# Gates and first inputs in halves, dummy products from a constant, a new order of work, and a first pick from rounded part and rest

## The chip, the cores and the metric

One Trainium2 chip, of which the kernel uses one core. The metric is the device time of one execution in microseconds. TensorE multiplies, VectorE, ScalarE and POOL (GpSimd) do elementwise work and sums, SP only issues DMAs; ScalarE issues DMAs too, on a queue of its own.

## The reference

The input `x` has 32 batches of 32 rows of 256 features, the condition `q` is 32 x 128. Two layers are added to `x` in turn:

```
qe0 = relu(q @ W3_0 + b3_0)
x1  = x + relu(((32 * x + sum_rows(x)) * qe0) @ W2_0 + b2_0)

qe1 = relu(q @ W3_1 + b3_1)
h[i, j] = relu(((x1[i] + x1[j]) * qe1) @ W1 + b1)      for all rows i, j of a batch
x2  = sum_j h[i, j]
out = x1 + relu(x2 @ W2_1 + b2_1)
```

## The kernel before, in words

**Tiling.** The batches are cut into 4 groups of 8 batches, 256 rows each. In transposed layout a group is a tile of 128 partitions (features) by 2 halves `k` of 256 columns (rows), so a step for group `g` and half `k` handles 128 x 256 values.

**Layer 0.** The gates `qe` come from four small products, two per layer (`gates` on TensorE, L621), whose bias and relu ScalarE applies (`gates`, L303). VectorE sums the rows of each batch (`summed`), POOL multiplies `x` by the gate (`gated`), VectorE combines (`mixed`; for the first half of group 0 `first_mixed` and `first_gated`) into `zT`. TensorE multiplies by the weights (`lin0_first`, `lin0_half`), and `layer0` on VectorE adds `x` plus bias, which ScalarE prepared (`shifted`), and gives `x1`. `gated1` multiplies by the gate of layer 1 and gives `uT`.

**Layer 1, two ways.** Since the pair (i, j) equals (j, i), only the 496 pairs of distinct rows are formed. Group 0 (`OWN`) does it in transposed layout: `own1_half` on TensorE, `own_rows` on ScalarE gives `aT`, POOL forms all 32 x 32 sums of a batch half in `pair(n)` (16 of them, in 8 slots), VectorE sums absolute values in `add_up(n)`; relu(a) is got from a and |a|, with `own_total`, `own_linear` and `own_sum` for the linear part. Groups 1 to 3 do it on TensorE: `lin1_half` and `rows` give `a2`, a row-major tile; `pair_sums(k)` for k = 0 to 11 (four chunks for each of three groups) adds two rows for each of 124 pairs by a product with a 0/0.5 matrix, in four strips of 32 rows into four PSUM banks `z_ps`; I call this a pick below. All picks but the first use two terms, `high` (a2 rounded by ScalarE, `high_part`) and `low` (the rest, by POOL, `low_part`), with the rounded matrix `pick_r`; the first uses `a2` itself and `pick_sb`. The relu of each strip is a `cut`, on ScalarE or VectorE as the table `ON_VECTOR` says (12 of 48 on VectorE), and `sum_pairs(k)` sums the pairs by a second 0/1 product. `with_self` adds the pair (i, i), `turns` transposes, `turned` copies, `lin2_half`, `lin2_own`, `lin2_end` multiply by the last weights, and `layer1` gives the output `y`.

**Order.** Each engine runs a list that is written out by hand, at the end of its block; there are no loops at run time. The engines wait for one another by semaphores. TensorE's list begins with dummy products (`warm`) on a tile `warm_sb` that POOL fills first:

```
pe.wait_ge(s_warm, 1)
warm(8)
warm(3, P)
gates(0)
warm(2)
gates(1)
warm(1)
lin0_first(0)
```

Two DMA queues bring the inputs: on SP q_sb up to the weights of the layer 0 gates (149 KB), then two weights, b1, the pick matrix, the gather matrix, the identity and the last weight; on ScalarE x of group 0, the layer 1 part of q_sb, and x of groups 1 to 3.

Of the kernel before, what the change touches and what calls it, by code (L numbers as in the profile page):

```python
# [11 lines left out]
P = 128  # L12
# [23 lines left out]
AT_W3 = AT_B1 + KD  # L36
Q0 = AT_W3 + D
# [3 lines left out]
ON_VECTOR = [(0,), (1,), (3,), (), (0, 1), (3,), (2,), (), (2, 3), (1,), (1,), (3,)]  # L41
# [12 lines left out]
def build(nc, xT, q_pack, b1, w_lin, ident_m, pick_m, gather_m, outT):  # L54
    ctx = ExitStack()
    with ctx:
# [44 lines left out]
        warm_sb = sb("warm_sb", [P, W], BF16)  # L101
# [12 lines left out]
        s_q = [sem(f"s_q{layer}") for layer in range(2)]  # L114
# [7 lines left out]
        s_warm = sem("s_warm")  # L122
# [70 lines left out]
        def gates_ps(layer):  # L193
            return (end_ps, turn_ps)[layer]
# [18 lines left out]
        lin_end = [z_ps[2], z_ps[3]]  # L213
# [4 lines left out]
        def _(sp):  # L218
# [21 lines left out]
        def _(pool):  # L240
            def gated(g, k=None):
                at = slice(0, KD) if k is None else slice(k, k + 1)
                pool.wait_ge(s_x[g], 16)
                pool.wait_ge(s_qe, 1)
                nc.gpsimd.tensor_tensor(by_batch(xq[:, g, :])[:, at], by_batch(x_sb[:, g, :])[:, at],  # L245
                                        gate(0, g)[:, at], ALU.mult).then_inc(s_xq[g], KD if k is None else 1)

            def gated1(g):
                pool.wait_ge(s_x1[g], KD)
                pool.wait_ge(s_qe, 2)  # L250
# [25 lines left out]
            nc.gpsimd.memset(warm_sb[:, :], 1.0).then_inc(s_warm, 1)  # L276
            gated(0, 1)
            gated(1)
            gated(2)
            gated(3)  # L280
# [3 lines left out]
            for n in range(2, 5):  # L284
                pair(n)
            gated1(3)
            pair(5)
            low_part(2)
            for n in range(6, 11):
                pair(n)  # L290
            low_part(3)
            for n in range(11, UNITS):
                pair(n)
# [3 lines left out]
        def _(act):  # L297
            act.dma_start(x_sb[:, 0, :], xT[:, 0, :]).then_inc(s_x[0], 16)
            act.dma_start(q_sb[:, Q0:], q_pack[:, Q0:]).then_inc(s_q[1], 16)
            for g in (1, 2, 3):  # L300
                act.dma_start(x_sb[:, g, :], xT[:, g, :]).then_inc(s_x[g], 16)

            def gates(layer):  # L303

                act.wait_ge(s_qe_ps, layer + 1)
                if layer == 1:
                    act.wait_ge(s_cols, 3)
                for k in range(KD):
                    bias = q_sb[:, AT_B3 + k:AT_B3 + k + 1] if layer == 0 else twice_b3[:, k:k + 1]
                    last = nc.scalar.activation(qe[:, layer, k, :], gates_ps(layer)[:, k * P:k * P + BATCHES],  # L310
                                                ACT.Relu, bias=bias, scale=1.0 + layer)
                last.then_inc(s_qe, 1)

            def shifted(g, k):
                act.wait_ge(s_x[g], 16)
# [18 lines left out]
            def cut(k, *strips):  # L334
                for s in strips:
                    assert on_scalar(k, s)
                    act.wait_ge(s_z, STRIPS * k + s + 1)
                    if k >= RING:
                        act.wait_ge(s_sum, k - RING + 1)
                    nc.scalar.activation(h[:, k % RING * STRIPS + s, :], z_ps[s][:, :],  # L340
                                         ACT.Relu).then_inc(s_h_act, 1)
# [8 lines left out]


            act.wait_ge(s_warm, 1)
            nc.scalar.activation(first_act[:, :], warm_sb[:, 0:1], ACT.Relu)
            gates(0)
            shifted(0, 0)
            shifted(0, 1)
            gates(1)
            shifted(1, 0)
            shifted(1, 1)
            shifted(2, 0)  # L360
            shifted(2, 1)
            shifted1(0, 0)
            own_rows(0)
            shifted(3, 0)
            shifted(3, 1)
            act.wait_ge(s_pick, 16)
            nc.scalar.copy(pick_r[:, :, :], pick_sb[:, :, :]).then_inc(s_pick_r, 1)
            high_part(1)
            cut(0, 1, 2)
            own_rows(1)  # L370
            cut(0, 3)
            shifted1(0, 1)
            cut(1, 0, 2, 3)
            cut(2, 0, 1, 2)
            shifted1(1, 0)
            shifted1(1, 1)
            high_part(2)
            cut(3, 0, 1, 2, 3)
            shifted1(2, 0)
            cut(4, 2, 3)  # L380
            cut(5, 0, 1, 2)
            turned(1)
            high_part(3)
            cut(6, 0, 1, 3)
            shifted1(2, 1)
            cut(7, 0, 1, 2, 3)
            cut(8, 0, 1)
            shifted1(3, 0)
            cut(9, 0, 2, 3)
            turned(2)  # L390
            cut(10, 0, 2, 3)
            shifted1(3, 1)
            cut(11, 0, 1, 2)
            turned_end(0)
# [3 lines left out]
        def _(dve):  # L398
# [95 lines left out]
            def cut(k, *strips):  # L494
                for s in strips:
                    assert not on_scalar(k, s)
                    dve.wait_ge(s_z, STRIPS * k + s + 1)
                    if k >= RING:
                        dve.wait_ge(s_sum, k - RING + 1)
                    nc.vector.tensor_scalar(h[:, k % RING * STRIPS + s, :], z_ps[s][:, :], 0.0, None,  # L500
                                            ALU.max).then_inc(s_h_dve, 1)
# [54 lines left out]
            gated_sum(2)  # L556
            layer0(1, 1)
            gated1(1, 0)
            gated1(1, 1)
            summed(3)  # L560
            mixed(2)
            gated_sum(3)
            mixed(3)
            rows(1)
            add_up(0)
            layer0(2, 0)
            layer0(2, 1)
# [308 lines left out]
```

## Time and profile before

| | |
|---|---|
| median of 3 runs | 60.63 us (60.34 to 60.8) |
| profiled execution | 60.83 us, its span 59.0 us |
| TensorE busy | 53.7 us (91%), 331 products |
| VectorE busy | 46.5 us (79%) |
| ScalarE busy | 32.5 us (55%) |
| POOL busy | 39.8 us (67%) |
| mean granted TensorE clock | 0.992 |
| share of the chain of waits | TensorE 83%, DMA 9%, VectorE 2% |

The span runs from the first to the last instruction; the execution's time has 1.83 us more around it. The chain of waits is followed back from the last instruction, at each step to what released it, so its shares say which engine the end hangs on. A float32 product is two records in the trace, so "x16" on a line of `lin0` is eight products. TensorE's records overlap: the busy time of a group is a little longer than the distance to the start of the next.

### The profile page before, as it was taken

To read this page: it belongs to the slowest core of one execution; us is meant where nothing else is said; L and a number is where in the kernel's file an instruction comes from. 1 tells how busy PE (TensorE), PEld (TensorE's weight loads), DVE (VectorE), ACT (ScalarE), POOL (GpSimd) and SP (SyncE) were. 2 spreads that over 40 slices of the span, in tenths; PEclk is the share of its full clock that TensorE was granted. 3 is DMA by queue.
4 is the path that set the end of the run, shared out by engine and by line. 5 is a ranking of instruction groups with operands and counts; after the bars stand their busy time and mean duration, and the time that the engine had idled before them with its cause. 6 is when DMAs were issued, how large, how long until landed. Compare 5 with 4: busy or idle time off the path is not lost.

```text
span 59.0 us, 993 instructions
## 1 busy us (share of the span) xinstructions
PE 53.7 (91%) x331; PEld 29.7 (50%) x331; DVE 46.5 (79%) x80; ACT 32.5 (55%) x68; POOL 39.8 (67%) x30
## 2 busy tenths in 40 slices
PE   1995999998999999999999999999999999999800
PEld 0232787884883866242373333527163255289700
DVE  0000869899989949989997999999899998998630
ACT  0081169323822875569994498978769758104000
POOL 4000077900999999999599999999999999300000
PEclk9999999999999999999999999999999999999996
DMA  0589999300000000000000000000004000000572
GB/s 0 88 195 352 335 364 350 108 0 0 0 0 0 0 0 0 17 0 0 0 0 0 0 6 0 0 0 11 0 0 178 0 0 0 0 0 0 214 243 77
DMA packets 3236, 3.74 MB, mean 63 GB/s; under 512 B 288, under 2 KB 2208, under 8 KB 3232
## 3 DMA queue, kind: packets, MB, share of 16 engines
q1 hardware_dynamic: 2512, 2.51, 12.9%
q10 hardware_dynamic: 720, 1.18, 6.7%
q8 instruction: 2, 0.03, 0.2%
q14 instruction: 2, 0.02, 0.1%
HBM read 2.64 MB, written 1.05 MB: 63 GB/s over the span
## 4 chain that ended last, share of the span: by engine, by line
PE 83%; DMA 9%; DVE 2%; issue 1%; DVEq 1%
PE sum_ps L717 20%; PE z_ps L632 10%; PE z_ps L698 10%; PE turn_ps L632 9%; DMA q_sb<-q_pack_in 9%; PE lin_ps L632 7%; PE end_ps L671 7%; PE z_ps L702 4%; PE lin_ps L671 4%; PE lin_ps L619 2%; PE end_ps L626 2%; PE turn_ps L723 2%; PE z_ps L695 2%; PE end_ps L632 1%; PE turn_ps L626 1%
## 5 line engine op out<-in xcount | busy, mean ns | idle before, releaser
L271 POOL TENSOR_TENSOR pairs<-aT 128x1024 f32<-128x1024 f32 x16 | 30.1, 1916 | 2.9 <-ACT aT L327 2.9
L340 ACT ACTIVATE h<-z_ps 128x512 f32<-128x512 f32 x36 | 19.0, 598 | 7.9 <-PE z_ps L702 6.5
L470 DVE TENSOR_REDUCE pair_sum<-pairs 128x32 f32<-128x1024 f32 x16 | 18.8, 1208 | 0.0
L717 PE MATMUL sum_ps<-h,gather_sb 128*32 128x512 f32 x96 | 12.6, 604 | 0.0
L500 DVE TENSOR_SCALAR h<-z_ps 128x512 f32<-128x512 f32 x12 | 8.0, 684 | 1.2 <-PE z_ps L702 1.2
L245 POOL TENSOR_TENSOR xq<-x_sb,qe 128x512 f32<-128x512 f32 (+1 forms) x4 | 3.7, 941 | 6.8 <-ACT qe L310 6.4
L619 PE MATMUL lin_ps<-warm_sb 128*128 128x512 bf16 (+1 forms) x15 | 6.0, 549 | 1.3 <-POOL warm_sb L276 1.3
L698 PE MATMUL z_ps<-high,pick_r 32*128 32x512 f32 x44 | 6.5, 496 | 0.0
L698 PEld LDWEIGHTS z_ps<-high,pick_r 32*128 32x128 f32 x44 | 2.7, 181 | 6.4 <-ACT h L340 4.2
L702 PE MATMUL z_ps<-low,pick_r 32*128 32x512 f32 x44 | 5.2, 398 | 0.0
L534 DVE TENSOR_SCALAR neg_b<-q_sb 128x4 f32<-128x4 f32 x1 | 0.2, 170 | 5.8 <-DMA q_sb<-q_pack_in 5.8
L322 ACT ACTIVATE x1b<-x,q_sb 128x256 f32<-128x256 f32 x8 | 4.0, 517 | 0.9 <-DVE x L445 0.9
L632 PE MATMUL z_ps<-zT,wl_sb 128*128 128x256 f32 x16 | 4.3, 430 | 0.0
L263 POOL TENSOR_TENSOR low<-a,high 128x512 fp32r<-128x512 f32 x3 | 3.8, 1282 | 0.6 <-ACT high L332 0.6
L717 PEld LDWEIGHTS sum_ps<-h,gather_sb 128*32 128x32 f32 x96 | 2.1, 108 | 4.2 <-issue 2.7
L671 PE MATMUL end_ps<-wl_sb,uT 128*128 128x256 f32 x16 | 4.0, 390 | 0.2 <-DVE uT L452 0.2
L632 PEld LDWEIGHTS z_ps<-zT,wl_sb 128*128 128x128 f32 x16 | 3.7, 230 | 0.7
L671 PEld LDWEIGHTS end_ps<-wl_sb,uT 128*128 128x128 f32 x16 | 2.9, 189 | 1.9 <-issue 1.5
L619 PEld LDWEIGHTS lin_ps<-warm_sb 128*128 128x128 bf16 x15 | 2.0, 140 | 3.6 <-issue 2.2
L632 PE MATMUL turn_ps<-zT,wl_sb 128*128 128x256 f32 x16 | 3.8, 379 | 0.0
L632 PE MATMUL lin_ps<-x2T,wl_sb 128*128 128x256 f32 x12 | 3.6, 405 | 0.0
L316 ACT ACTIVATE xb<-x_sb,q_sb 128x256 f32<-128x256 f32 x8 | 3.5, 502 | 0.0
(64 smaller groups left out, 67.0 us busy)
## 6 DMA issues: line engine op xcount, KB each, us to landing
x_sb<-xT_in ACTq DMA_DIRECT2D x4, 256.0 KB, 7.0
wl_sb<-w_lin_in SPq DMA_DIRECT2D x3, 256.0 KB, 7.3
outT<-y SPq DMA_DIRECT2D x3, 256.0 KB, 2.3
pick_sb<-pick_in SPq DMA_DIRECT2D x1, 256.0 KB, 8.4
outT<-y SPq DMA_DIRECT2D x2, 128.0 KB, 2.2
q_sb<-q_pack_in SPq DMA_DIRECT2D x1, 149.0 KB, 5.0
q_sb<-q_pack_in ACTq DMA_DIRECT2D x1, 128.0 KB, 4.9
b_sb<-b_in SPq DMA_DIRECT2D x1, 128.0 KB, 8.2
```

The costliest lines, as they stand in the source:

```text
L263: nc.gpsimd.tensor_tensor(low[:, g, :], a2[:, g, :], high[:, g, :], ALU.subtract).then_inc(s_low[g], 1)
L271: nc.gpsimd.tensor_tensor(pairs[:, n % SLOTS, :, :], rows.unsqueeze(2).to_broadcast([P, N, N]), rows.unsqueeze(1).to_broadcast([P, N, N]), ...
L322: nc.scalar.activation(half(x1b, g, k), half(x1, g, k), ACT.Identity, bias=q_sb[:, at:at + 1]).then_inc(s_x1b[g], 1)
L340: nc.scalar.activation(h[:, k % RING * STRIPS + s, :], z_ps[s][:, :], ACT.Relu).then_inc(s_h_act, 1)
L470: nc.vector.tensor_reduce(pair_sum[:, n * N:(n + 1) * N], pairs[:, n % SLOTS, :, :], mybir.AxisListType.X, ALU.add, apply_absolute_value=T ...
L500: nc.vector.tensor_scalar(h[:, k % RING * STRIPS + s, :], z_ps[s][:, :], 0.0, None, ALU.max).then_inc(s_h_dve, 1)
L619: nc.tensor.matmul(lin_ps[:, 0:width], warm_sb[:, 0:P], warm_sb[:, 0:width], start=True, stop=True)
L632: mm = nc.tensor.matmul(out, wl_sb[:, n, k, k_out * P:(k_out + 1) * P], rhs[:, k, :], start=(k == 0), stop=(k == KD - 1))
L671: mm = nc.tensor.matmul(lin1_ps(g)[:, t * D:(t + 1) * D], uT[:, g, (k * PER + t) * P:(k * PER + t + 1) * P], wl_sb[:, 1, k, :], start=(k = ...
L698: nc.tensor.matmul(z_ps[s][:, :], pick_r[at, c, :], high[at, g, :], start=True, stop=False)
L702: nc.tensor.matmul(z_ps[s][:, :], pick_r[at, c, :], low[at, g, :], start=False, stop=True).then_inc(s_z, 1)
L717: mm = nc.tensor.matmul(sum_ps[s * N:(s + 1) * N, :], gather_sb[:, c, :], h[:, k % RING * STRIPS + s, :], start=(c == 0), stop=(c == CHUNK ...
```

## The change

- The dummy products read a constant instead of `warm_sb`; the memset and its semaphore go, and ScalarE's first activation reads a constant too. Before `gates(0)` there are 9 wide and 6 narrow dummies (before 8 and 3), behind it 4 narrow and one wide. The dummies between and behind the layer 1 gates and before `lin1_half(1, 0)` go.
- q_sb's layer 0 part comes in two halves, the first on SP, the second on ScalarE's queue; x of group 0 in two halves, likewise. Behind them SP has weight 0, x of group 2, b1, pick, gather, identity, weight 2; ScalarE has the layer 1 part of q_sb, x of group 1, weight 1, x of group 3.
- The layer 0 gates have a semaphore value and a PSUM bank for each half. `gates(1)` on TensorE moves behind `lin0_first(0)`.
- VectorE sums x of group 0 in two halves, and prepares the small columns only after `first_mixed`.
- The first pick is made as the others, from `high`, `low` and `pick_r`, and waits for `low_part(1)`.
- `own1_half(1)` moves ahead of `lin1_half(1, 0)`; `lin1_half(3, 1)` behind `pair_sums(6)`; `turns(1)`, `lin2_half(1, .)` and `lin2_half(2, 0)` move by a step. The lists of the other engines get a new order and `ON_VECTOR` another choice of strips, again 12.
- The last product's halves get banks of their own, `(z_ps[2], z_ps[3])` and `(sum_ps, z_ps[0])`, and a semaphore step each.

```diff
-ON_VECTOR = [(0,), (1,), (3,), (), (0, 1), (3,), (2,), (), (2, 3), (1,), (1,), (3,)]
+ON_VECTOR = [(3,), (1,), (1,), (), (0, 3), (1,), (2,), (1,), (2,), (3,), (0,), (3,)]
...
-        lin_end = [z_ps[2], z_ps[3]]
+        lin_end = [(z_ps[2], z_ps[3]), (sum_ps, z_ps[0])]
...
# SP
-            sp.dma_start(q_sb[:, 0:Q0], q_pack[:, 0:Q0]).then_inc(s_q[0], 16)
+            sp.dma_start(q_sb[:, 0:Q_HALF], q_pack[:, 0:Q_HALF]).then_inc(s_q[0], 16)
+            sp.dma_start(x_sb[:, 0, 0:GR], xT[:, 0, 0:GR]).then_inc(s_x[0], 16)
             weight(0)
-            weight(1)
+            sp.dma_start(x_sb[:, 2, :], xT[:, 2, :]).then_inc(s_x[2], 16)
...
# POOL
             gated(1)
+            gated(3)
             gated(2)
-            gated(3)
             pair(0)
             pair(1)
             low_part(1)
...
# ScalarE
-            act.dma_start(x_sb[:, 0, :], xT[:, 0, :]).then_inc(s_x[0], 16)
-            act.dma_start(q_sb[:, Q0:], q_pack[:, Q0:]).then_inc(s_q[1], 16)
-            for g in (1, 2, 3):
-                act.dma_start(x_sb[:, g, :], xT[:, g, :]).then_inc(s_x[g], 16)
+            act.dma_start(q_sb[:, Q_HALF:Q0], q_pack[:, Q_HALF:Q0]).then_inc(s_q[1], 16)
+            act.dma_start(x_sb[:, 0, GR:], xT[:, 0, GR:]).then_inc(s_x0b, 16)
+            act.dma_start(q_sb[:, Q0:], q_pack[:, Q0:]).then_inc(s_q[2], 16)
+            act.dma_start(x_sb[:, 1, :], xT[:, 1, :]).then_inc(s_x[1], 16)
+            act.dma_start(wl_sb[:, 1, :, :], w_lin[1].rearrange("(k p) e -> p k e", p=P)).then_inc(s_wl[1], 16)
+            act.dma_start(x_sb[:, 3, :], xT[:, 3, :]).then_inc(s_x[3], 16)
...
+            first()
+            shifted(0, 0)
             gates(0)
+            shifted(1, 0)
             shifted(0, 1)
+            shifted(1, 1)
             gates(1)
...
             shifted(2, 0)
+            shifted1(1, 0)
             own_rows(0)
...
# VectorE
+            summed0(0)
+            summed0(1)
             first_mixed()
+            columns()
             first_gated()
             gated_sum(0)
             mixed(0, 1)
             summed(1)
             gated_sum(1)
+            mixed(1)
+            layer0(0, 0)
             gate_copy()
...
# TensorE
-                    nc.tensor.matmul(lin_ps[:, 0:width], warm_sb[:, 0:P], warm_sb[:, 0:width], start=True, stop=True)
+                    nc.tensor.matmul(lin_ps[:, 0:width], nc.const_aps.tensor(1.0, (P, P), BF16),
+                                     nc.const_aps.tensor(1.0, (P, width), BF16), start=True, stop=True)
...
-                pe.wait_ge(s_q[layer], 16)
...
+                    pe.wait_ge(s_q[KD if layer else k], 16)
...
                 if k == 0:
-                    pe.wait_ge(s_pick, 16)
                     pe.wait_ge(s_x1[OWN], KD)
                     pe.wait_ge(s_x1[1], KD)
-                    pe.wait_ge(s_a2[1], 1)
-                if k == 1:
                     pe.wait_ge(s_pick_r, 1)
-                    pe.wait_ge(s_low[1], 1)
-                if c == 0 and k > 0:
+                if c == 0:
                     pe.wait_ge(s_low[g], 1)
...
-            pe.wait_ge(s_warm, 1)
-            warm(8)
-            warm(3, P)
+            warm(9)
+            warm(6, P)
             gates(0)
-            warm(2)
-            gates(1)
+            warm(4, P)
             warm(1)
             lin0_first(0)
+            gates(1)
             lin0_first(1)
             lin0_half(1, 0)
             lin0_half(1, 1)
             own1_half(0)
-            warm(1)
+            own1_half(1)
             lin1_half(1, 0)
             lin1_half(1, 1)
             lin0_half(2, 0)
             lin0_half(2, 1)
             pair_sums(0)
-            own1_half(1)
...
             lin1_half(3, 0)
-            lin1_half(3, 1)
             pair_sums(4)
             sum_pairs(3)
             pair_sums(5)
+            turns(1)
             sum_pairs(4)
-            turns(1)
             pair_sums(6)
+            lin1_half(3, 1)
             sum_pairs(5)
+            pair_sums(7)
             lin2_half(1, 0)
-            pair_sums(7)
             sum_pairs(6)
-            lin2_half(1, 1)
             pair_sums(8)
             sum_pairs(7)
+            lin2_half(1, 1)
             pair_sums(9)
             turns(2)
             sum_pairs(8)
             pair_sums(10)
+            lin2_half(2, 0)
             sum_pairs(9)
-            lin2_half(2, 0)
```

## Rows read from the trace of the kernel before

**Rows 1.** The page: busy us and share by engine; GB/s in 40 slices.
```profile
PE 53.7 (91%) x331; PEld 29.7 (50%) x331; DVE 46.5 (79%) x80; ACT 32.5 (55%) x68; POOL 39.8 (67%) x30
...
GB/s 0 88 195 352 335 364 350 108 0 0 0 0 0 0 0 0 17 0 0 0 0 0 0 6 0 0 0 11 0 0 178 0 0 0 0 0 0 214 243 77
```

**Rows 2.** The chain of waits, its start: start us, us, what.
```profile
5.83 1.22 PE end_ps L626 x4
7.05 0.85 PE lin_ps L619 x2
7.91 0.85 PE turn_ps L626 x4
```

**Rows 3.** TensorE in order of time: start us, us, line, output and inputs, count.
```profile
1.31 3.91 PE L619 MATMUL lin_ps<-warm_sb 128*128 128x512 bf16 x11 [1.31 <-POOL warm_sb L276]
...
8.98 1.71 PE L632 MATMUL z_ps<-zT,wl_sb 128*128 128x256 f32 x4
...
10.26 3.02 PE L632 MATMUL z_ps<-zT,wl_sb 128*128 128x256 f32 x13
...
13.11 1.03 PE L632 MATMUL turn_ps<-uT,wl_sb 128*128 128x256 f32 x4
```

**Rows 4.** DMA issues: queue, count, KB, us to landing; the last, L301, min/median/max.
```profile
x_sb<-xT_in ACTq DMA_DIRECT2D x1, 256.0 KB, 4.9
q_sb<-q_pack_in SPq DMA_DIRECT2D x1, 149.0 KB, 5.0
q_sb<-q_pack_in ACTq DMA_DIRECT2D x1, 128.0 KB, 4.9
...
DMA to landing us min/median/max: 6.6/7.5/8.0
```

**Rows 5.** VectorE, ScalarE and POOL in order of time, 6 to 13 us.
```profile
6.03 0.69 DVE L401 TENSOR_REDUCE sum_ps<-x_sb 128x16 f32<-128x512 f32 x1
...
7.67 0.42 DVE L426 TENSOR_TENSOR zT<-sum_ps,qe 128x256 f32<-128x256 f32 x1 [0.49 <-ACT qe L310]
...
9.76 0.69 DVE L435 SCALAR_TENSOR_TENSOR zT<-xq,sum_ps 128x512 f32<-128x512 f32 x1
...
11.22 0.87 DVE L445 SCALAR_TENSOR_TENSOR x<-z_ps,neg_b,xb 128x256 f32<-128x256 f32 x2 [0.17 <-issue]
12.02 0.74 DVE L452 SCALAR_TENSOR_TENSOR uT<-x,sum_ps 128x256 f32<-128x256 f32 x2
...
7.09 0.47 ACT L310 ACTIVATE qe<-end_ps,q_sb 128x32 f32<-128x32 f32 x2 [2.38 <-PE end_ps L626]
...
9.73 2.06 POOL L245 TENSOR_TENSOR xq<-x_sb,qe 128x512 f32<-128x512 f32 x2 [0.31 <-DMA x_sb<-xT_in]
```

**Rows 6.** POOL's first pairs and rest; the first two picks in the chain.
```profile
14.73 3.77 POOL L271 TENSOR_TENSOR pairs<-aT 128x1024 f32<-128x1024 f32 x2 [2.94 <-ACT aT L327]
18.46 1.27 POOL L263 TENSOR_TENSOR low<-a,high 128x512 fp32r<-128x512 f32 x1
...
18.29 1.07 PE z_ps L695 x8
...
22.15 0.44 PE z_ps L698 x4
22.59 0.23 PE z_ps L702 x3
```

**Rows 7.** A pick that waits, in the chain; four relus of one pick on ScalarE.
```profile
32.87 0.87 PE z_ps L698 x4
...
28.65 2.05 ACT L340 ACTIVATE h<-z_ps 128x512 f32<-128x512 f32 x4
```

**Rows 8.** The end: the last VectorE pair in order of time, and in the chain.
```profile
55.93 0.61 DVE L527 SCALAR_TENSOR_TENSOR y<-z_ps,neg_b,x1b 128x128 f32<-128x128 f32 x2 [0.28 <-PE z_ps L632]
...
55.93 0.35 DVE y L527
```

**Rows 9.** Last microsecond: us, PE busy, PEclk (granted clock), DMA share, GB/s.
```profile
58.00:59.00 1.00, 0.00 (x0) 0.57 0.00 1
```

More of the change, by code:

```diff
@@ L113, in build @@
         s_x = per_group("s_x_in")
-        s_q = [sem(f"s_q{layer}") for layer in range(2)]
+        s_q = [sem(f"s_q{part}") for part in range(3)]
+        s_x0b = sem("s_x0b")
         s_wl = [sem(f"s_wl{n}") for n in range(3)]
@@ L283, in _ @@
             low_part(1)
-            for n in range(2, 5):
-                pair(n)
+            pair(2)
+            pair(3)
+            pair(4)
+            pair(5)
             gated1(3)
-            pair(5)
             low_part(2)
-            for n in range(6, 11):
-                pair(n)
+            pair(6)
+            pair(7)
+            pair(8)
+            pair(9)
             low_part(3)
-            for n in range(11, UNITS):
-                pair(n)
+            pair(10)
+            pair(11)
+            pair(12)
+            pair(13)
+            pair(14)
+            pair(15)
             own_sum(0)
@@ L332, in high_part, with cut @@
                 nc.scalar.copy(high[:, g, :], a2[:, g, :]).then_inc(s_high[g], 1)
[L334 to L341, printed above, removed]
+            def cut(k, s):
+                assert on_scalar(k, s)
+                act.wait_ge(s_z, STRIPS * k + s + 1)
+                if k >= RING:
+                    act.wait_ge(s_sum, k - RING + 1)
+                nc.scalar.activation(h[:, k % RING * STRIPS + s, :], z_ps[s][:, :], ACT.Relu).then_inc(s_h_act, 1)
             def turned(g):
@@ L349, in turned_end, with first, pick_parts @@
                 nc.scalar.copy(rows_of(x2T, LAST, t), by_half(turn_end[t][:, 0:D])).then_inc(s_x2T[LAST], 1)
-            act.wait_ge(s_warm, 1)
-            nc.scalar.activation(first_act[:, :], warm_sb[:, 0:1], ACT.Relu)
+            def first():
+                nc.scalar.activation(first_act[:, :], nc.const_aps.tensor(1.0, (P, 1), F32), ACT.Relu)
+            def pick_parts():
+                act.wait_ge(s_pick, 16)
+                nc.scalar.copy(pick_r[:, :, :], pick_sb[:, :, :]).then_inc(s_pick_r, 1)
@@ L367, in _ @@
-            nc.scalar.copy(pick_r[:, :, :], pick_sb[:, :, :]).then_inc(s_pick_r, 1)
+            pick_parts()
             high_part(1)
-            cut(0, 1, 2)
-            own_rows(1)
-            cut(0, 3)
-            shifted1(0, 1)
[L373 to L391, printed above, removed]
+            cut(0, 0)
+            cut(0, 1)
+            cut(0, 2)
+            shifted1(2, 0)
+            shifted1(2, 1)
+            cut(1, 0)
+            cut(1, 2)
+            cut(1, 3)
+            cut(2, 0)
+            cut(2, 2)
+            cut(2, 3)
@@ new lines, in _ @@
+            high_part(2)
+            cut(3, 0)
+            cut(3, 1)
+            cut(3, 2)
+            cut(3, 3)
+            cut(4, 1)
+            cut(4, 2)
+            cut(5, 0)
+            cut(5, 2)
+            cut(5, 3)
+            turned(1)
+            shifted1(3, 0)
+            cut(6, 0)
+            cut(6, 1)
+            cut(6, 3)
+            high_part(3)
+            cut(7, 0)
+            cut(7, 2)
+            cut(7, 3)
+            shifted1(1, 1)
+            cut(8, 0)
+            cut(8, 1)
@@ L392, in _ @@
+            cut(8, 3)
+            cut(9, 0)
+            cut(9, 1)
+            cut(9, 2)
+            turned(2)
+            cut(10, 1)
+            cut(10, 2)
+            shifted1(0, 1)
+            cut(10, 3)
+            cut(11, 0)
+            cut(11, 1)
+            cut(11, 2)
+            turned_end(0)
             shifted1(3, 1)
-            cut(11, 0, 1, 2)
-            turned_end(0)
             turned_end(1)
@@ L492, in own_sum, with cut @@
                                         ALU.add).then_inc(s_x2T[OWN], 1)
[L494 to L501, printed above, removed]
+            def cut(k, s):
+                assert not on_scalar(k, s)
+                dve.wait_ge(s_z, STRIPS * k + s + 1)
+                if k >= RING:
+                    dve.wait_ge(s_sum, k - RING + 1)
+                nc.vector.tensor_scalar(h[:, k % RING * STRIPS + s, :], z_ps[s][:, :], 0.0, None,
+                                        ALU.max).then_inc(s_h_dve, 1)
             def with_self(g):
@@ L555, in _ @@
             layer0(1, 0)
-            gated_sum(2)
             layer0(1, 1)
@@ L559, in _ @@
             gated1(1, 1)
+            summed(2)
+            gated_sum(2)
+            mixed(2)
             summed(3)
-            mixed(2)
+            rows(1)
             gated_sum(3)
             mixed(3)
-            rows(1)
-            add_up(0)
             layer0(2, 0)
```

148 lines of the change are left out of this document (71 added, 77 removed).

## The prediction

> **What bounds the kernel now.** I read the busy shares first: TensorE is busy for 91% of a span of 59.0 us [rows 1]. The chain of waits, read from its start, then shows how: from the landing of q_sb at 5.8 us to the last product at 55.9 us [rows 2, 8] it is nearly all TensorE, one group behind the other. So a microsecond counts if TensorE starts its real work earlier, has less to do, or waits less; elsewhere it counts only once it makes TensorE wait.
>
> The chain's first stretch holds what can be shortened. After the gates of layer 0 (1.22 us) come two dummies (0.85), the gates of layer 1 (0.85) and one dummy more (half of 0.85), and only then `lin0_first`, whose first record starts at 8.98 [rows 2, 3]. All of it is at the lower clock. A dummy of 512 bf16 columns takes 0.43, which is 512 columns at 1.2 GHz; the first records of `lin0_first` start 0.43 apart (8.98, ..., 10.26), the 13 after 10.26 fit into 3.02 us, some 0.22 each [rows 3]. So the clock rose to 2.4 GHz at about 10.3 us. Before that TensorE ran dummies from 1.31 to 5.22 and then idled 0.6 us until q_sb was there at 5.8 [rows 3, 4].
>
> **The start, part by part.** Times here are those of the profiled execution.
>
> Dummies from a constant: the memset of warm_sb goes, so TensorE starts at about 0.75 instead of 1.31 (TensorE, SP and ScalarE leave the same start barrier; SP's first DMA is at 0.74). Nine wide ones of 0.43 and six of a quarter of that end at 0.75 + 3.84 + 0.64 = 5.25. ScalarE's first activation needs no wait either; its table load hides that.
>
> q_sb in halves, on both queues: 149 KB on SP and 256 KB on ScalarE's queue, 405 KB in all, landed at 5.79 and 5.63 [rows 4]. Now 149 KB go first, in two DMAs side by side. Bounds: no gain (5.8, if the start of a queue and not its bytes sets the landing), or far earlier (about 4.5). I take 5.2, as 256 KB of competing bytes are gone and the queues move some 350 GB/s [rows 1], which is 0.7 us. Anything from 4.5 to 5.25 gives the same time, since the dummies end at 5.25. So `gates(0)` starts at 5.3, not 5.83, with no gap before it.
>
> x0 in halves: 149 + 256 KB are the same 405 KB, so I take 5.75 for both (bounds 5.3, and 6.05, where the second DMA of ScalarE's queue landed before). VectorE then does two half sums of about 0.36 (0.69 for a whole [rows 5]), `first_mixed` at 6.5, three small columns, and `first_gated` at 7.2, not 7.67 [rows 5]. ScalarE's gates, 0.47 for both after both products [rows 5], are there by 7.0 and are not what comes last. The half zT is ready at 7.6 instead of 8.1.
>
> TensorE's order: `gates(0)` to 6.5, then four narrow dummies and one wide one, 0.85 at the lower clock, to 7.35, and `lin0_first(0)` at 7.65, not 8.98. Removed from the path are 0.43 of dummies; `gates(1)` now comes behind `lin0_first(0)` and costs the same there.
>
> The clock: from 0.75 on TensorE is busy without a gap, where before it idled 0.6 us. I expect the rise soon after 7 us instead of at 10.3. Bounds: no change of it (10.3), or by 5. With it `lin0_first(0)`, `gates(1)` and `lin0_first(1)` take 0.86 + 0.43 + 0.86 and end at 9.8. The Trainium skill ("TensorE: Matmul & The Clock Gate", What's actually happening) says that one kernel can show quite different numbers of slow products from run to run; by that some runs would go as in rival A.
>
> Then x1 decides. Its landing was at 1.65 + 6.6 = 8.2 [rows 4]; with fewer bytes ahead on its own queue but wider packets beside it I take 8.1 (7.6 to 8.7). POOL's `gated(1)`, 1.03 [rows 5], ends at 9.2, and `mixed(1)` 0.69 runs to 10.0, where it started at 9.76 [rows 5]. `lin0_half(1, .)` starts at 10.05; it needs 1.73 and `own1_half(0)` follows at 11.8. VectorE's two `layer0` and two `gated1` took 1.54 together (11.22 to 12.76 [rows 5]); with `gate_copy` between them they end at 11.7, just in time. `own1_half(0)` started at 13.11 [rows 3], so the lead is **1.3 us**. On ScalarE `own_rows(0)` now stands behind `shifted(1, 0)` and `shifted1(1, 0)`; the latter waits for layer0(1, 0) at about 12.1 and ends about when `own1_half(0)` does: no loss, at worst 0.3.
>
> **The first pick from rounded part and rest.** It was 8 records in 1.07 us; as all the others it becomes 0.44 plus about 0.23 [rows 6], 0.4 less. But it now waits for `low_part(1)`, which POOL does behind `pair(0)` and `pair(1)`: 3.77 + 1.27 [rows 6], so it is ready 5.1 after the first pairs start. Before, those began at 14.73, low ended at 19.73 and nobody waited. With a lead of 1.3 low is there at 18.4, while TensorE, which has done `own1_half(1)` early in the slot of a dummy, has everything before the pick done at 17.0. So TensorE stands for 1.4 us. It costs nothing net: before, from 19.78 on, there came the rest of `own1_half(1)` and `lin0_half(3, .)` until 22.15 [rows 6]; now the pick (0.67) and `lin0_half(3, .)` (1.73) end at 18.4 + 2.4 = 20.8, again 1.3 ahead. The 0.4 and the earlier `own1_half(1)` are swallowed by the wait, whose cover is gone; **POOL is what is late next**, and as it too starts its pairs 1.3 earlier, its end moves alike.
>
> **The middle.** Work on TensorE is the same. Two waits for relus show in the chain, of about 0.4 each: at pick 5, where 0.44 became 0.87 [rows 7], and at pick 9, both with only `sum_pairs` between them and the pick before. Pick 5 keeps its wait; pick 9 gets `lin2_half(1, 1)` ahead of it (+0.4), and `low_part(3)` a pair earlier on POOL frees pick 8 (about +0.1). Against it, `lin1_half(3, 1)` (0.86, as `lin0_half`) no longer stands before pick 4, and ScalarE has `high_part(2)` and four relus of 2.05 together [rows 7] to do there: -0.3. Sum **+0.2** (bounds -0.6, three new waits of 0.3 beside the gain of pick 9, and +0.5, where VectorE's add_up of the last pairs takes over as bound).
>
> **The tail.** The last product has its two output halves in banks of their own with a semaphore each. Of VectorE's two last instructions, 0.61 together, only the last one, 0.35, stays behind the last product [rows 8]: **+0.26** (bounds 0 and 0.3). The later `layer1(1, .)` hides before `lin2_own(0)`; its output DMA moves from 44 to 49 us, with nothing queued behind it before 52.
>
> Other edits (loops written out, `cut` for one strip, semaphores by half, `mixed(2)` and `summed(2)` later, x3 before x2 on POOL, where x3 lands at 10.6 and its product is used after 14) I cost at nothing: VectorE's and POOL's spare time before 15 us hides them; without it `mixed(2)` could cost 0.3.
>
> **Sum.** 1.3 + 0.2 + 0.26 = 1.8. The profiled execution took 60.83 us (span 59.0 and 1.83 around it), 0.2 above the median of 60.63. 60.83 - 1.8 = 59.0; against the median 58.85. I say **58.9**.
>
> **Rivals.**
> A, the clock does not rise earlier. For: no row shows a rise other than at 10.3. Against: the idle gap that stood before it is gone. Then 7.65 + 1.71 + 0.85 + 0.86 = 11.1, `own1_half(0)` at 12.75, lead 0.36; in all 0.8, **59.8**. Chance 0.15.
> B, halves bring nothing. For: q_sb with 149 KB and x0 with 256 KB landed within 0.2 us of each other, so bytes may not decide; by bytes `gates(0)` is earlier, by this it stays at 5.8, a gap of 0.55 returns, and with it the late rise: lead 0.2 to 0.4, **59.9**. The Trainium skill ("DMA: Bandwidth & Descriptors", Rules for kernel authors) says the same of two halves and of two issuing engines: they share the same 16 engines, and only issue time is saved. Chance 0.12.
> C, the new order loses in the middle what I call +0.2, by waits at picks 4, 7 and 9: lead 1.3 + 0.26 - 0.7, **59.8**. Chance 0.12.
> D, on the other side: TensorE's wait for `low_part(1)` lets the clock fall. In the last microsecond, after the last product at 55.9, it is granted at 0.57 [rows 9]; 1.4 us of standing is over twice the longest wait that the clock survived or that preceded a slow stretch (0.6). The price is what a slow stretch such as 5.83 to 10.3 costs, half of 4.5: 2.2 us. **61.1**, with A 62.0. It decides once the clock is at 1.2 GHz after 18.4. Against: products are dense on both sides of the wait. Chance 0.09.
>
> My forecast has 0.52. Bounds of 1% (60.02 and 61.24) are about what can be told from no change. Faster: 0.50 of mine, 0.18 of A and B, 0.06 of C, 0.74. Slower: D with A or a longer wait, and 0.02 of the rest, 0.09. Same: 0.17. The range goes from 58.2 (x1 at 7.6, +0.5 in the middle) to 60.3 (A to C with 0.4 more).
>
> **What will show it.** `gates(0)` at 5.3 with no idle before it; records of `lin0_first` 0.22 apart; `lin0_half(1, .)` at 10 after x1; a TensorE wait of about 1.4 us on POOL's low before the first pick; pick 1 at 20.8; pick 9 without a wait; one VectorE instruction of 0.35 after the last product. I am wrong if q_sb lands after 5.5, the records start 0.43 apart past 8.5, or the middle from pick 1 to the last product is longer than 33.8 us.

## The result and the profile after

The changed kernel takes **60.14 us** (median of 20 runs, 59.84 to 61.97), the kernel before 60.48 (20 runs, 60.23 to 60.9); the ratio is 0.9934, with an interval of 0.9909 to 0.996. So the change gains 0.4 us, where 1.6 were forecast. The profiled executions took 60.83 before and 60.06 after, 0.77 apart, so half of what the two traces show between them is not in the medians; where it comes from is told below. Three of the 20 runs of the changed kernel, which took 61.55 to 61.97 us at a mean granted clock of 0.97, are left out of the ratio.

The page of the changed kernel, busy us and shares:

```profile
span 58.2 us, 1006 instructions
PE 51.6 (89%) x336; PEld 28.4 (49%) x336; DVE 47.1 (81%) x81; ACT 32.9 (56%) x68; POOL 39.3 (67%) x29
```

TensorE is busy for 2.1 us less than in [rows 1], but the span is only 0.8 shorter. The start of it in order of time:

```profile
0.77 4.64 PE L666 MATMUL lin_ps<-const-bfloat16-1.0 128*128 128x512 bf16 x15 [0.77 <-PEq L903]
5.21 0.61 PE L674 MATMUL end_ps<-q_sb 128*128 128x128 f32 x2
5.66 0.39 PE L674 MATMUL z_ps<-q_sb 128*128 128x128 f32 x2
5.88 0.61 PE L666 MATMUL lin_ps<-const-bfloat16-1.0 128*128 128x128 bf16 x5
7.64 1.10 PE L679 MATMUL z_ps<-zT,wl_sb 128*128 128x256 f32 x4 [1.15 <-DVE zT L468]
8.58 0.61 PE L674 MATMUL turn_ps<-q_sb 128*128 128x128 f32 x4
9.02 3.05 PE L679 MATMUL z_ps<-zT,wl_sb 128*128 128x256 f32 x12
11.91 1.03 PE L679 MATMUL turn_ps<-uT,wl_sb 128*128 128x256 f32 x4
12.78 1.03 PE L679 MATMUL lin_ps<-uT,wl_sb 128*128 128x256 f32 x4
13.64 1.89 PE L718 MATMUL end_ps<-wl_sb,uT 128*128 128x256 f32 x8
15.37 1.89 PE L679 MATMUL turn_ps<-zT,wl_sb 128*128 128x256 f32 x8
19.04 0.51 PE L736 MATMUL z_ps<-high,pick_r 32*128 32x512 f32 x4 [1.78 <-POOL low L264]
19.71 1.99 PE L679 MATMUL turn_ps<-zT,wl_sb 128*128 128x256 f32 x8
21.63 0.51 PE L736 MATMUL z_ps<-high,pick_r 32*128 32x512 f32 x4
```

The gates start at 5.21, and from 5.66 on the records are those of the full clock: four of `lin0_first(0)` fit into 1.10 us from 7.64. `own1_half(0)` starts at 11.91, not at 13.11 [rows 3]: a lead of 1.2. And `own1_half(1)` is done by 13.64 too, so that TensorE has done everything before the first pick at 17.26. Then it stands for 1.78 us, the longest wait of its whole trace, for POOL's low, the rest that `low_part(1)` makes. At pick 1 the lead is 22.08 - 21.63 = 0.45.

POOL in the same stretch:

```profile
11.88 2.06 POOL L246 TENSOR_TENSOR xq<-x_sb,qe 128x512 f32<-128x512 f32 x2 [2.68 <-issue]
13.89 3.77 POOL L272 TENSOR_TENSOR pairs<-aT 128x1024 f32<-128x1024 f32 x2
17.62 1.27 POOL L264 TENSOR_TENSOR low<-a,high 128x512 fp32r<-128x512 f32 x1
```

Here POOL idles for 2.68 us ahead of `gated(3)`, though the products of x1 were long done: x3 was issued as the sixth DMA of ScalarE's queue at 3.12 and took 8.6 us to land, at 11.7. (Before, it was the fifth, was issued at 2.6 and took 8.0, so it landed at 10.6 [rows 4].) Then come `gated(3)` and `gated(2)`, and only then `pair(0)`, at 13.89, whose input was there at 13.45. So POOL leads [rows 6] by 0.84 and not by 1.2.

The end of VectorE's list:

```profile
55.03 0.35 DVE L570 SCALAR_TENSOR_TENSOR y<-sum_ps,neg_b,x1b 128x128 f32<-128x128 f32 x1 [0.17 <-PE sum_ps L679]
55.41 0.35 DVE L570 SCALAR_TENSOR_TENSOR y<-z_ps,neg_b,x1b 128x128 f32<-128x128 f32 x1
```

It ends at 55.76, where it was 56.54 [rows 8]: 0.78, of which the tail is what exceeds TensorE's lead there (0.52, its last record ends at 55.37 and ended at 55.89): 0.26.

### The profile page after: what moved, and what is told of

The parts are those of the page before. It is cut to its first block, busy times and chain, and to the rows that moved or that the text cites. A ratio compares the mean times of both kernels' runs of the same rounds, so it can differ in the third digit from the quotient of the medians.

```text
span 58.2 us, 1006 instructions
## 1 busy us (share of the span) xinstructions
PE 51.6 (89%) x336; PEld 28.4 (49%) x336; DVE 47.1 (81%) x81; ACT 32.9 (56%) x68; POOL 39.3 (67%) x29
## 4 chain that ended last, share of the span: by engine, by line
PE 62%; DVE 1%; issue 0%; DVEq 0%
PE sum_ps L754 20%; PE z_ps L736 10%; PE turn_ps L679 7%; PE lin_ps L679 6%; PE z_ps L739 5%; PE lin_ps L718 4%; PE end_ps L718 4%; PE turn_ps L760 2%; PE z_ps L679 2%; PE end_ps L679 1%; DVE y L570 1%; PE sum_ps L679 1%; PE z_ps L760 1%; DVEq L569 0%
## 5 line engine op out<-in xcount | busy, mean ns | idle before, releaser
L666 PE MATMUL lin_ps<-const-bfloat16-1.0 128*128 128x512 bf16 (+1 forms) x20 | 5.3, 438 | 0.8 <-PEq L903 0.8
L442 DVE TENSOR_REDUCE sum_ps<-x_sb 128x8 f32<-128x256 f32 x2 | 0.8, 423 | 5.4 <-DMA x_sb<-xT_in 5.4
L666 PEld LDWEIGHTS lin_ps<-const-bfloat16-1.0 128*128 128x128 bf16 x20 | 2.3, 131 | 3.3 <-issue 3.3
L679 PEld LDWEIGHTS z_ps<-zT,wl_sb 128*128 128x128 f32 x16 | 2.8, 190 | 2.1 <-DMA wl_sb<-w_lin_in 1.5
```

What stands on the lines that cost most here:

```text
L666: nc.tensor.matmul(lin_ps[:, 0:width], nc.const_aps.tensor(1.0, (P, P), BF16), nc.const_aps.tensor(1.0, (P, width), BF16), start=True, sto ...
L679: mm = nc.tensor.matmul(out, wl_sb[:, n, k, k_out * P:(k_out + 1) * P], rhs[:, k, :], start=(k == 0), stop=(k == KD - 1))
```

## The experiments

Two theories stood against each other. Theory 1: the first pick's wait for `low_part(1)` swallows what the start and the order gain. Theory 2: POOL and VectorE carry the end whatever TensorE does. All ratios are against the kernel before.

**First pick back, and x3 last on POOL.** Three kernels on one chip: `e1` has POOL's `gated(2)` ahead of `gated(3)`, `e2` the first pick as before, `e12` both.

```diff
# e1 and e12, POOL
             gated(1)
-            gated(3)
             gated(2)
+            gated(3)
# e2 and e12, TensorE, pair_sums
+                    if k == 0:
+                        nc.tensor.matmul(z_ps[s][:, :], pick_sb[at, c, :], a2[at, g, :], start=True,
+                                         stop=True).then_inc(s_z, 1)
```

> The changed kernel with POOL's gated(2) ahead of gated(3) again, so that POOL waits for the late x3 only once gated(2) is done. Theory 1 (the lead is lost to POOL's wait for x3, which pushes pair(0) and with it low_part(1) and the first pick): pair(0) starts at about 13.5 us instead of 13.9, the first pick at 18.65 instead of 19.04, time 0.4 below the changed kernel's 60.1, so 59.7. Theory 2 (the end hangs on VectorE and POOL in the middle whatever TensorE does): POOL starts 0.4 earlier but VectorE does not follow, 60.0 to 60.1.

> The changed kernel with the first pick from a2 and pick_sb as before, everything else of the change kept. TensorE's wait of 1.8 us before the first pick goes and the pick costs 0.4 more; pick 1 can then start at about 20.3 instead of 21.7. Theory 1 (TensorE carries the end, the wait for the rest swallowed the lead): about 1.0 to 1.4 less, 58.8 to 59.1. Theory 2 (POOL's 16 pairs and VectorE's sums carry the end as soon as TensorE leads): 0 to 0.3 less, 59.8 to 60.1, with TensorE waiting later in the middle instead.

> Both edits of the two kernels before in one. Theory 1: at most what the pick alone gives plus a little, since TensorE no longer waits for POOL at the first pick: 58.8 to 59.1. Theory 2: the gain is that of POOL's earlier start, 0.4, whatever the pick does: 59.6 to 59.8.

Measured: e1 59.84 us (0.9903, 0.9867 to 0.9938), e2 **58.96** (0.9758, 0.9726 to 0.979), e12 58.70 (0.9713, 0.9682 to 0.9744). TensorE of e2:

```profile
15.27 1.89 PE L679 MATMUL turn_ps<-zT,wl_sb 128*128 128x256 f32 x8
17.09 1.14 PE L741 MATMUL z_ps<-a,pick_sb 32*128 32x512 f32 x8
18.16 1.99 PE L679 MATMUL turn_ps<-zT,wl_sb 128*128 128x256 f32 x8
20.08 0.50 PE L744 MATMUL z_ps<-high,pick_r 32*128 32x512 f32 x4
```

No wait before the pick, and pick 1 is 1.55 us earlier than in the changed kernel (0.1 of that is there already at `own1_half(0)`); 1.2 of it reaches the end. Where 0.3 goes, the same trace shows:

```profile
27.56 1.10 PE L718 MATMUL end_ps<-wl_sb,uT 128*128 128x256 f32 x4 [0.29 <-POOL uT L252]
```

POOL's `gated1(3)` is now late for `lin1_half(3, 0)`. With x3 last (e12) this wait is gone. So theory 1 holds, and theory 2 for what is left: POOL comes next, 0.3 behind, though the intervals of e2 and e12 overlap. What e1 gives alone (0.3 by the medians, 0.2 by the ratios) can't be told from the change, as the two intervals overlap. Its trace:

```profile
12.10 1.03 PE L679 MATMUL turn_ps<-uT,wl_sb 128*128 128x256 f32 x4
18.86 0.50 PE L736 MATMUL z_ps<-high,pick_r 32*128 32x512 f32 x4 [1.42 <-POOL low L264]
13.72 3.77 POOL L272 TENSOR_TENSOR pairs<-aT 128x1024 f32<-128x1024 f32 x2 [0.73 <-ACT aT L337]
```

The first pick started at 18.86 instead of 19.04, but in this execution `own1_half(0)` was 0.19 late. Measured from there the pick comes after 6.76 us instead of 7.13, so the order on POOL is worth 0.37 at the pick, and `pair(0)` now waits for its own input and not for x3.

**The rest earlier on POOL.**

```diff
             pair(0)
+            low_part(1)
             pair(1)
-            low_part(1)
```

> The changed kernel with POOL's low_part(1) ahead of pair(1). The rest is ready at about 18.2 instead of 18.9, as it must wait for the rounded part at 17.0, and POOL stands from 15.8 to 17.0, so all later pairs come 0.5 to 1.2 later. Theory 1 (the first pick decides): 0.6 less, 59.5. Theory 2 (POOL's pairs decide): 0.5 to 1.1 more, 60.6 to 61.2.

60.31 us (0.9969, 0.9944 to 0.9994), between the two theories, and no better than the change (the intervals overlap). Its trace has both prices:

```profile
18.50 0.50 PE L736 MATMUL z_ps<-high,pick_r 32*128 32x512 f32 x4 [1.22 <-POOL low L264]
28.84 0.45 PE L718 MATMUL end_ps<-wl_sb,uT 128*128 128x256 f32 x1 [0.55 <-POOL uT L252]
...
17.09 1.27 POOL L264 TENSOR_TENSOR low<-a,high 128x512 fp32r<-128x512 f32 x1 [1.06 <-ACT high L342]
```

The pick is 0.54 earlier, but POOL stood 1.06 us for the rounded part, and TensorE pays for that at `lin1_half(3, 0)`. In this order POOL gives the rest sooner only by giving the pairs later.

**The first pick alone, in the kernel before.**

```diff
                 if k == 0:
-                    pe.wait_ge(s_pick, 16)
                     pe.wait_ge(s_x1[OWN], KD)
                     pe.wait_ge(s_x1[1], KD)
-                    pe.wait_ge(s_a2[1], 1)
-                if k == 1:
                     pe.wait_ge(s_pick_r, 1)
-                    pe.wait_ge(s_low[1], 1)
-                if c == 0 and k > 0:
+                if c == 0:
                     pe.wait_ge(s_low[g], 1)
...
-                    if k == 0:
-                        nc.tensor.matmul(z_ps[s][:, :], pick_sb[at, c, :], a2[at, g, :], start=True,
-                                         stop=True).then_inc(s_z, 1)
```

> The kernel before with only the first pick changed (from high, low and pick_r, behind low_part(1)). Theory 1 (TensorE's wait for POOL's rest goes straight into the time): the pick starts at 19.8 instead of 18.2 and takes 0.4 less, so 1.1 to 1.2 more than before, 61.6. Theory 2 (its wait is covered, as the prediction had it, by work that POOL sets anyway): 0 to 0.3 more, 60.5 to 60.8.

61.70 us (**1.0216**, 1.0169 to 1.0262): 1.3 slower. The edit has one price, whichever way it is measured: 1.2 taken out, 1.3 put in. Its start, which is that of the kernel before, also shows what the profiled execution of before could not:

```profile
5.02 1.17 PE L626 MATMUL end_ps<-q_sb 128*128 128x128 f32 x4
7.83 1.89 PE L632 MATMUL z_ps<-zT,wl_sb 128*128 128x256 f32 x8
10.59 1.99 PE L632 MATMUL z_ps<-zT,wl_sb 128*128 128x256 f32 x8 [0.86 <-DVE zT L435]
12.71 1.10 PE L632 MATMUL turn_ps<-uT,wl_sb 128*128 128x256 f32 x4
19.54 0.51 PE L690 MATMUL z_ps<-high,pick_r 32*128 32x512 f32 x4 [1.61 <-POOL low L263]
```

With the same instructions up to the first pick, q_sb landed 4.0 us after its issue, at 4.7, `lin0_first` runs at the full clock from 7.83 (eight records in 1.89 us), TensorE even waits 0.86 for zT, and `own1_half(0)` starts at 12.71 and not at 13.11 [rows 3]. So the late clock of [rows 3] does not come in every execution of this code, and 0.4 of the lead of 1.2 is against it.

**The start: dummies, halves, TensorE's order.**

```diff
# f2: e12 and
-            warm(9)
-            warm(6, P)
             gates(0)
-            warm(4, P)
-            warm(1)
             lin0_first(0)
# f3: e12 and
-            sp.dma_start(q_sb[:, 0:Q_HALF], q_pack[:, 0:Q_HALF]).then_inc(s_q[0], 16)
-            sp.dma_start(x_sb[:, 0, 0:GR], xT[:, 0, 0:GR]).then_inc(s_x[0], 16)
+            sp.dma_start(q_sb[:, 0:Q0], q_pack[:, 0:Q0]).then_inc(s_q[0], 16)
...
-            act.dma_start(q_sb[:, Q_HALF:Q0], q_pack[:, Q_HALF:Q0]).then_inc(s_q[1], 16)
-            act.dma_start(x_sb[:, 0, GR:], xT[:, 0, GR:]).then_inc(s_x0b, 16)
+            act.dma_start(x_sb[:, 0, :], xT[:, 0, :]).then_inc(s_x[0], 16)
# h1: the kernel before and
-            warm(8)
-            warm(3, P)
+            warm(9)
+            warm(6, P)
             gates(0)
-            warm(2)
-            gates(1)
+            warm(4, P)
             warm(1)
             lin0_first(0)
+            gates(1)
```

> The kernel e12_both (x3 last on POOL, first pick from a2) without any dummy product, so that TensorE starts with the gates at 3.1 us and stands until the first lin0. Theory 1 (the dummies make the clock rise before lin0): lin0's records start 0.43 apart until well past 10 us, own1_half(0) 0.9 to 1.7 later, 59.6 to 60.4. Theory 2 (TensorE waits for inputs until 10 us anyway, the clock is free): 58.7, no change.

> The kernel e12_both with q_sb and x of group 0 in one DMA each, in the order of the kernel before (the TensorE, VectorE and ScalarE orders kept). Theory 1 (halves let the start run 0.5 us earlier): q_sb lands at 5.8 instead of 3.1, TensorE idles 0.5 after the dummies, the clock rises later, 0.5 to 1.2 more: 59.2 to 59.9. Theory 2 (x1, which lands at about 8.1 either way, sets lin0_half(1), the halves hide before it): 58.7 to 58.9.

> The kernel before with only TensorE's start of the change: dummies from the constant (9 wide and 6 narrow), after gates(0) four narrow and one wide, gates(1) behind lin0_first(0); inputs, all other orders and the first pick as before. Theory 1 (TensorE's start is worth most of the 1.2 us lead, the halves little): lin0_half(1) still waits for mixed(1) at 10.45 but no longer for slow records, own1_half(0) at 12.4 instead of 12.7 to 13.1, 60.0 to 60.2. Theory 2 (without the halves the gap before the gates stays and the clock rises as late as before): no change, 60.4 to 60.5.

f2: 59.99 us (0.986, 0.9796 to 0.9924), six runs from 59.08 to 60.81, where those of e12 lie between 58.68 and 58.84; the ratio rests on three of the six, 59.08 to 59.97. The spread is part of the answer. In its profiled execution, of 60.01 us:

```profile
7.75 2.04 PE L679 MATMUL z_ps<-zT,wl_sb 128*128 128x256 f32 x4 [3.40 <-DVE zT L468]
9.59 1.06 PE L674 MATMUL turn_ps<-q_sb 128*128 128x128 f32 x4
10.44 3.07 PE L679 MATMUL z_ps<-zT,wl_sb 128*128 128x256 f32 x12
```

Four records take 2.04 us and not 1.10, and the gates of layer 1 are slow too, 0.85 us from their start to that of the next group: the clock is at 1.2 GHz until 10.4, and `own1_half(0)` comes at 13.35. The dummies are worth 0.9 us by the ratios and 1.3 by the medians.

f3 also puts weight 1 back on SP and x2 back on ScalarE's queue. 58.95 us (0.9746, 0.9708 to 0.9785): it can't be told from e12; the halves and their order are worth 0.2 by the medians and the ratios, by the intervals at most 0.6. In h1 the dummies read the constant and POOL's memset is gone too. 60.68 us (**1.0042**, 1.0014 to 1.007), a trifle slower. Its TensorE has the early clock, and waits:

```profile
7.60 1.10 PE L631 MATMUL z_ps<-zT,wl_sb 128*128 128x256 f32 x4 [0.57 <-DVE zT L424]
10.83 2.00 PE L631 MATMUL z_ps<-zT,wl_sb 128*128 128x256 f32 x8 [0.81 <-DVE zT L433]
12.96 1.10 PE L631 MATMUL turn_ps<-uT,wl_sb 128*128 128x256 f32 x4
...
8.91 1.05 POOL L245 TENSOR_TENSOR xq<-x_sb,qe 128x512 f32<-128x512 f32 x1 [1.22 <-DMA x_sb<-xT_in]
10.09 0.69 DVE L433 SCALAR_TENSOR_TENSOR zT<-xq,sum_ps 128x512 f32<-128x512 f32 x1 [0.18 <-POOL xq L245]
```

x1 landed at 8.8, POOL's product of it ended at 9.96, and `mixed(1)`, the last of the lines, started behind that at 10.09. `gate_copy`, which stands ahead of `mixed(1)` on VectorE and needs the gates of layer 1 that TensorE now makes later, had ended at 9.92, so it isn't what was waited for last. So neither theory had it: TensorE's start alone brings nothing, as the landing of x1 then decides. It was at 8.6 in f1 and at 8.05 in the changed kernel.

**The tail and the early half of own1.**

```diff
# f4: e12 and
-        lin_end = [(z_ps[2], z_ps[3]), (sum_ps, z_ps[0])]
+        lin_end = [z_ps[2], z_ps[3]]
...
+                dve.wait_ge(s_lin2[LAST], (t + 1) * KD)
                 for k in range(KD):
-                    dve.wait_ge(s_lin2[LAST], t * KD + k + 1)
# i1: e12 and, on TensorE (own_rows(1) on ScalarE follows it, behind cut(0, 1))
             own1_half(0)
-            own1_half(1)
+            warm(1)
             lin1_half(1, 0)
...
             pair_sums(0)
+            own1_half(1)
```

> The kernel e12_both with the banks and the single wait of the last product as before. Theory 1 (both last VectorE instructions again stand behind the last product): 0.26 more, 58.95. Theory 2 (the output DMA of the half before it is what the last one waits for): no change, 58.7.

> The kernel e12_both (58.7) with own1_half(1) back behind pair_sums(0), a wide dummy in its former place, and ScalarE's own_rows(1) back between the relus of the first pick. Theory 1 (own1_half(1) early fills a dummy and a wait for uT that TensorE has anyway, worth 0.7 at pick 1, and this is what the wait for the rest took away in the changed kernel): 59.2 to 59.5. Theory 2 (TensorE's order there is worth nothing, the 1.8 us of e12_both come from the start and the tail alone): 58.7 to 58.9.

f4: 59.14 us (0.9792, 0.9757 to 0.9828), 0.4 more than e12, and 0.31 between the two profiled executions. VectorE's last instructions in f4:

```profile
54.12 0.61 DVE L570 SCALAR_TENSOR_TENSOR y<-z_ps,neg_b,x1b 128x128 f32<-128x128 f32 x2 [0.28 <-PE z_ps L679]
```

They end at 54.73, in e12 (54.05 and 0.35) at 54.40, with TensorE's last record at the same time: 0.33, close to the 0.26 of the working. i1: 59.70 us (0.99, 0.987 to 0.9929), **1.0 more** than e12. Its pick 1 starts at 21.13 and that of e12 at 20.28, 0.85 later, of which 0.14 is there already at `own1_half(0)` (12.15 and 12.01), so 0.71 is the order's. In place of the half product it has this:

```profile
13.02 0.38 PE L666 MATMUL lin_ps<-const-bfloat16-1.0 128*128 128x512 bf16 x1
13.65 1.97 PE L718 MATMUL end_ps<-wl_sb,uT 128*128 128x256 f32 x8 [0.25 <-DVE uT L496]
```

The early `own1_half(1)` is worth 0.7 to 1.0, as it fills a dummy and a wait. The changed kernel has it too, and lost it again at the first pick. The parts, each from one trace, add up: `own1_half(0)` is 0.70 earlier in e12 than in f1, the early half gives 0.71 and the tail 0.33, 1.74 in all, where e12 is 1.8 faster than the kernel before. The new orders on VectorE and ScalarE and the new `ON_VECTOR` were not tested alone.

**Beyond the change.** g2 is e12 with x1 ahead of the layer 1 part of q_sb, x3 ahead of weight 1, and VectorE's `columns` first; i2 is g2 with weight 0 in two DMAs.

```diff
# g2
-            act.dma_start(q_sb[:, Q0:], q_pack[:, Q0:]).then_inc(s_q[2], 16)
             act.dma_start(x_sb[:, 1, :], xT[:, 1, :]).then_inc(s_x[1], 16)
+            act.dma_start(q_sb[:, Q0:], q_pack[:, Q0:]).then_inc(s_q[2], 16)
+            act.dma_start(x_sb[:, 3, :], xT[:, 3, :]).then_inc(s_x[3], 16)
             act.dma_start(wl_sb[:, 1, :, :], w_lin[1].rearrange("(k p) e -> p k e", p=P)).then_inc(s_wl[1], 16)
-            act.dma_start(x_sb[:, 3, :], xT[:, 3, :]).then_inc(s_x[3], 16)
# i2
-            weight(0)
+            for k in range(KD):
+                sp.dma_start(wl_sb[:, 0, k, :], w_lin[0, k * P:(k + 1) * P, :]).then_inc((s_wl[0], s_wl0b)[k], 16)
```

> The kernel e12_both (58.7) with x of group 1 ahead of the layer 1 part of q_sb on ScalarE's queue, x of group 3 ahead of weight 1, and VectorE's three small columns ahead of its first sums. Theory 1 (the landing of x1 at 8.1 and POOL's product behind it set the start of lin0_half(1)): x1 lands at 7.3 to 7.6, lin0_half(1) starts at 9.5 instead of 10.2, 58.1 to 58.3. Theory 2 (weight 0 and the bytes in all decide, x1 lands no sooner): 58.6 to 58.8.

> The kernel g2_x1_sooner (58.4) with weight 0 in two DMAs, one for each half of its rows, so that lin0_first(0) waits for 128 KB less. Theory 1 (its landing at 7.4 sets lin0_first(0) and so the whole chain, with x1 landed before): lin0_first(0) at 6.9, lin0_half(1) at 9.5 instead of 10.0, 57.9 to 58.1. Theory 2 (bytes before it and not its own size decide): 58.4.

g2: 58.44 us (0.9657, 0.9605 to 0.9709); i2: **58.14** (0.964, 0.9608 to 0.9671), the fastest here, 3.6% under the kernel before. x1, issued 0.5 us earlier and 5.5 us to landing, was there at about 7.2, and then weight 0 was last:

```profile
1.65 5.75 DMA wl_sb<-w_lin_in
7.45 1.13 PE z_ps L679 x4
```

In i2 `lin0_first(0)` starts at 7.06. The two ratios overlap; i2's own step is not told apart from g2.

## Why the prediction was wrong

The sum was 1.3 + 0.2 + 0.26 = 1.8 between profiled executions; they are 0.45 + 0.07 + 0.26 = 0.78 apart. The step that failed is the one that took the lead past the first pick: "It costs nothing net", with pick 1 at 20.8 and still 1.3 ahead. Pick 1 came at 21.63, and of the measured lead of 1.2 only 0.45 was left.

- **The lead at own1_half(0)**: 1.3 forecast, 1.2 measured. q_sb landed at 3.0 instead of 5.2, which changes nothing, as the dummies hold TensorE to 5.2 in either case. zT was ready at 7.5 (7.6 forecast), `lin0_first(0)` at 7.64 (7.65), x1 at 8.05 (8.1).
- **POOL's queue behind x3, costed at nothing.** The prediction put the order `gated(3)`, `gated(2)` at nothing, since "x3 lands at 10.6 and its product is used after 14". The 10.6 was read from the old trace, but the change makes x3 the sixth DMA of its queue, behind weight 1, and it landed at 11.7; in g2, where it is the fifth again and ahead of weight 1, it landed at 9.5. At 10.6 both products would have been done by 12.7, before `pair(0)` had its input at 13.45; at 11.7 they hold POOL to 13.89. `pair(0)` and through it `low_part(1)` and the first pick were 0.45 late: low was there at 18.89, not at 18.4.
- **From low to pick 1**: 2.4 forecast, 2.74 measured (18.89 to 21.63): 0.15 until the pick starts, and `lin0_half(3, .)` at 1.92 instead of 1.73.
- **What "nothing net" hid.** These two make the 0.8 by which pick 1 missed 20.8. The wait itself was forecast (1.4; measured 1.78), and also that it swallows the 0.4 and the early `own1_half(1)`; but only what was left against the kernel before was booked. As an edit of its own the first pick costs 1.2 (e2) to 1.3 (f1), three times the whole gain of the change, and the early half that it swallowed is worth 0.7 to 1.0 (i1).
- **The middle**: +0.2 forecast; from pick 1 to the last record it was 33.81 us and is 33.74, so +0.07. Pick 9 lost its wait as forecast. "Work on TensorE is the same" did not quite hold: `lin1_half(3, .)`, one group of eight records before, is two of four, and costs 0.2 more, as the chains before (first line) and after show:

```profile
29.28 1.92 PE end_ps L671 x8
...
28.83 1.06 PE end_ps L718 x4
34.91 1.06 PE end_ps L718 x4
```

- **The tail**: +0.26 forecast, 0.26 and 0.33 (f4) measured.
- **What the sum was made against.** I took the profiled execution as 0.2 over the median of three runs; over 20 runs it is 0.35 above. The clock's rise at 10.3 in [rows 3], on which the early rise was to gain, is not what that code always does (f1: full clock at 7.83). This is a further 0.4 of the miss: 0.77 between traces, 0.34 between medians.

Of the rivals, A did not happen (records 0.23 apart). Of B the premise fell, as q_sb landed 2 us sooner and no gap or late rise came; but f3 puts only 0.2 on the halves. C did not happen, the middle lost nothing. D named the right place and another mechanism: TensorE's wait for low costs because POOL is late; in the profiled execution the records behind the 1.78 us are those of the full clock. The mean of 0.97 in the three runs named with the result has no trace to say where the clock was low, and one run of f3, whose first pick does not wait, has it too (60.57 us, 0.971). So whether the clock ever falls at that wait stays open.

## What to carry to other kernels

Moving a consumer to an input that another engine makes later has the price of that engine's queue up to the input, and is to be priced against the same order without the move, not against the old kernel; a gain elsewhere hides it otherwise. When the order of the DMAs changes, landings read from the old trace hold no longer; for each wait on one, read what stands behind it in the engine's list, and not only when its own result is used. And one trace of a start whose clock may rise early or late is one draw: the gain of an early rise belongs into the sum only as far as several runs of the old kernel show the late one.

## What the runs showed of the hardware

- Small DMAs issued first land early: the halves of q_sb (85 and 64 KB) landed 2.3 and 2.4 us after their issue, where 149 KB beside 256 KB took 5.0 [rows 4], and 4.0, 4.3 and 4.4 in f1, f3 and h1; the halves of x0 behind them took 4.2 and 4.5. For the kernel time this is worth 0.2, at most 0.6 (f3). In the changed kernel (first two lines) and in f1:

```profile
q_sb<-q_pack_in SPq DMA_DIRECT2D x1, 85.0 KB, 2.3
q_sb<-q_pack_in ACTq DMA_DIRECT2D x1, 64.0 KB, 2.4
...
q_sb<-q_pack_in SPq DMA_DIRECT2D x1, 149.0 KB, 4.0
```

  The Trainium skill ("DMA: Bandwidth & Descriptors", Anatomy of one DMA) has, for DMAs that GpSimd issues, a fit of 2.0 us plus the bytes at 436 GB/s. For 85 KB that is an estimate of 2.2, and the first row, of a DMA that SP issues, agrees; for 149 KB it is an estimate of 2.3, and the rows with other DMAs beside it (4.0 to 5.0) do not. The Trainium skill ("DMA: Bandwidth & Descriptors", Rules for kernel authors), cited under rival B, speaks of two halves of the partitions; here the halves are of the columns, and what is gained is the order in which they come.
- The same start ran differently from one execution to the next: q_sb landed at 5.8 in [rows 4] and at 4.7 in f1. In the first TensorE idled 0.6 us ahead of the gates and its records were slow to 10.3; in the second it did not idle, and they were at full clock by 7.83. The 15 dummies that e12 and e2 share took 3.89 us in one and 4.64 in the other, so the clock had risen within them or only behind them. In f3 they took 3.78, and 0.56 us of idling behind them did not lower the clock. With no dummies (f2) the records at 7.75 are slow. These are single traces of each; that the gap of 0.6 us is what delayed the rise in [rows 3] is not shown.
- One small VectorE instruction on the columns, mostly of 0.16 us, took 0.59 in the changed kernel:

```profile
6.51 0.16 DVE L579 TENSOR_SCALAR quarter_b<-q_sb 128x2 f32<-128x2 f32 x1
6.58 0.59 DVE L581 TENSOR_SCALAR twice_b<-q_sb 128x2 f32<-128x2 f32 x1
...
6.52 0.62 POOL L246 TENSOR_TENSOR xq<-x_sb,qe 128x256 f32<-128x256 f32 x1 [6.08 <-ACT qe L319]
```

It started 0.06 us after POOL's first product (6.52 to 7.14) and ended 0.03 after it. The same 0.59 stands in f2, f3 and i1, each time with a start 0.05 or 0.06 us behind that of POOL's product. In e12 and e1 it started just before the product, in e3 at its end, and took 0.16. So it waits for POOL's product where it starts inside it; no run was made to test that, and why it does is not shown. g2 has these instructions out of the way.
